# Clipping the norms of queries and keys by a reduction over pairs of columns in a fused attention and feed-forward kernel on Trainium2

## The edit

Each tile of each of the two norms gets a tile of its own with pairs of columns. GpSimd fills the second column of every pair with 1e-24 once, at the head of the stage. The sum over a head goes to the first column, and the clip is a maximum taken by a reduction over the pair, written to the old tile. In the second layer the sum waits, in addition, for the clip of the first layer on the same tile.

```diff
@@ later_layers
         ss, ln_ss, rn = ([tiles(f"{n}{i}", [P, FH]) for i in range(2)] for n in ("ss", "ln_ss", "rn"))
+        floored = [tiles(f"floored{i}", [P, FH, 2]) for i in range(2)]
@@ gpsimd
+            for tile in floored[0] + floored[1]:
+                pool.memset(tile[:, :, 1], 1.0e-24).then_inc(S("floors"), 1)
             for l in range(DEPTH):
                 pool.memset(hT[l][:, 0:1], 0.0).then_inc(S("zeroed"), 1)
@@ vector, steps nq and nk
                     wait_nth(dve, f"squares_{op[1]}", "a" + op[1], l, t)
-                    dve.tensor_reduce(ss[i][t][:], heads(sq[i][t][:]), AX.X, ALU.add).then_inc(S(f"sums_{op[1]}"), 1)
+                    if l:
+                        dve.wait_ge(S(f"clipped_{op[1]}"), NTH[op, l - 1, t] + 1)
+                    dve.tensor_reduce(floored[i][t][:, :, 0], heads(sq[i][t][:]), AX.X, ALU.add).then_inc(S(f"sums_{op[1]}"), 1)
                     dve.wait_ge(S(f"sums_{op[1]}"), NTH[step] + 1)
-                    dve.tensor_scalar(ss[i][t][:], ss[i][t][:], 1e-24, None, ALU.max).then_inc(S(f"clipped_{op[1]}"), 1)
+                    dve.wait_ge(S("floors"), 2 * QT)
+                    dve.tensor_reduce(ss[i][t][:], floored[i][t][:], AX.X, ALU.max).then_inc(S(f"clipped_{op[1]}"), 1)
```

## The computation

```python
def reference(...):                      # cut to what matters
    x = x + latent_attention(layernorm(x))
    return x + ffn(layernorm(x))         # two layers:

def l2norm(t):
    return t / jnp.clip(jnp.linalg.norm(t, axis=-1, keepdims=True), 1e-12)

def _layer(x, wqkv, qs, ksc, wo, lg, lb, w1, b1, w2, b2):   # DEPTH = 2, 8 heads of 64
    q, k, v = jnp.split(shift_token(x) @ wqkv, 3, axis=-1)
    q = l2norm(q) * qs
    k = l2norm(k) * ksc
    q, k = rotary_xpos(q, k)
    x = x + local_attention(q, k, v) @ wo
    h = layernorm(shift_token(x)) @ w1 + b1
    a, g = jnp.split(h, 2, axis=-1)
    return x + (a * gelu(g)) @ w2 + b2
```

## Baseline

| | |
|---|---|
| time, median of 3 runs | 509.43 us (507.89 to 511.32) |
| the profiled execution: its own time | 509.85 us |
| its span, slowest core (all cores) | 506.9 us (500.9 to 506.9) |
| mean granted TensorE clock of the cores | 0.932 to 0.949 |
| busy: PE, VectorE, ScalarE, GpSimd | 86%, 74%, 55%, 59% |
| chain of waits from 395 us on: VectorE sums L1321, adds of cosine and sine terms L1311 and L1317 | 5.4%, 5.6%, 6.2% of that stretch |
| the same chain: "issue" | 13.3% of that stretch |

### Profiler output for the unedited kernel

How to read it: one execution, slowest core, us unless ns; L and a number is a source line. 1 busy time by engine, 2 the same in 40 slices (tenths; PEclk the granted TensorE clock), 3 DMA queues, 4 the chain that set the end, 5 groups by cost and what they waited for, 6 DMA issues and landing times. The chain is left out here.

```text
span 506.9 us, 8130 instructions; the slowest of 8 cores (500.9 to 506.9 us)
## 1 busy us (share of the span) xinstructions
PE 433.9 (86%) x2709; PEld 314.6 (62%) x2709; DVE 375.3 (74%) x701; ACT 279.8 (55%) x580; POOL 297.7 (59%) x265
## 2 busy tenths in 40 slices
PE   1775288999999999999999999999988658897796
PEld 1533276866676775776777767777765324674486
DVE  6587977697878678778778688777522399959974
ACT  2555102465655655755746646746534347887964
POOL 1320211687888887887798788888878482004110
PEclk9997555799999999999999999999999887999998
DMA  7930000000000000134000000000000120000100
GB/s 161 240 88 2 1 0 0 1 1 1 2 0 2 1 2 1 22 91 132 7 6 1 5 5 4 6 6 1 5 7 1 52 52 1 2 1 21 32 1 16
DMA packets 14219, 12.44 MB, mean 25 GB/s; under 512 B 4726, under 2 KB 11904, under 8 KB 14116
## 3 DMA queue, kind: packets, MB, share of 16 engines
q1 hardware_dynamic: 12980, 11.35, 9.4%
q10 hardware_dynamic: 1200, 0.59, 0.5%
HBM read 10.38 MB, written 0.20 MB: 21 GB/s over the span
## 5 line engine op out<-in xcount | busy, mean ns | idle before, releaser
L807 POOL TENSOR_TENSOR psum<-psum,pr 128x712 f32<-128x712 f32 (+1 forms) x96 | 142.9, 1489 | 24.1 <-ACT pr L736 17.3
L841 DVE TENSOR_REDUCE mneg<-ps 128x1 f32<-128x768 f32 (+2 forms) x96 | 103.0, 1086 | 37.9 <-PE ps L570 37.6
L736 ACT ACTIVATE pr<-ps 128x712 f32<-128x712 f32 (+2 forms) x128 | 89.0, 695 | 65.8 <-PE ps L588 63.5
L586 PE MATMUL ps<-qL,kH 96*128 96x356 f32 (+1 forms) x128 | 48.5, 379 | 1.5 <-DVE kx L825 0.6
L788 POOL TENSOR_TENSOR kLw<-kx,kHw 96x1024 fp32r<-96x1024 f32 x16 | 38.7, 2418 | 16.9 <-ACT kHw L722 16.9
L604 PE MATMUL ps<-pr,V 128*32 128x356 f32 (+2 forms) x256 | 48.1, 440 | 0.0
L604 PE MATMUL ps<-pr,cN 128*32 128x356 f32 (+2 forms) x256 | 48.1, 440 | 0.0
L586 PEld LDWEIGHTS ps<-qL,kH 96*128 96x128 f32 x128 | 24.4, 191 | 30.2 <-issue 25.5
L588 PE MATMUL ps<-qH,kHw 98*128 98x356 f32 (+1 forms) x128 | 40.9, 319 | 0.0
L704 ACT ACTIVATE kx<-ps 32x1024 f32<-32x1024 f32 x16 | 16.3, 1017 | 44.4 <-PE ps L559 44.3
L588 PE MATMUL ps<-qH,kH 98*128 98x356 f32 (+1 forms) x128 | 40.6, 318 | 0.0
(11 more groups left out here) (269 smaller groups left out, 1147.7 us busy)
## 6 DMA issues: line engine op xcount, KB each, us to landing
wqkv<-in_w_qkv SPq DMA_DIRECT2D x1, 1536.0 KB
f_vO<-f_vN SPq DMA_DIRECT2D x10, 128.0 KB, 2.3
wk<-in_w_wink SPq DMA_DIRECT2D x1, 768.0 KB, 9.6
wselk<-in_w_selk SPq DMA_DIRECT2D x1, 768.0 KB, 6.5
w<-in_w SPq DMA_DIRECT2D x1, 682.0 KB
wq<-in_w_q SPq DMA_DIRECT2D x1, 576.0 KB, 11.2
x<-in_x SPq DMA_DIRECT2D x2, 256.0 KB, 5.8
x<-in_x ACTq DMA_DIRECT2D x2, 256.0 KB, 8.6
```

Of the source, the lines that this page charges most:

```text
L586: pe.matmul(o, kH[a][kb][0:QK, keys], qL[a][b][:, lo:], start=True, stop=False)
L736: act.activation(pr[(KT * u + i) % NPR][:, :, lo:], pair(k)[:, :, lo:NQ], ACT.Exp).then_inc(free[k], 1)
L807: pool.tensor_tensor(psum[u % 2][:, :, lo:], psum[u % 2][:, :, lo:], tile[:, :, lo:], ALU.add).then_inc(S("summed"), 1)
L841: dve.tensor_reduce(mneg[:, QT * a + j:QT * a + j + 1], pair(k)[:, :, 0:w], AX.XY, ALU.max, negate=True).then_inc(free[k], 1)
```

## Timing with the edit

Faster: a run takes 0.65% less time than it did.

The changed kernel takes 506.66 us (median of 12 runs), the kernel before, beside it, 510.76 us. The ratio is 0.9935, with a 95% interval of 0.9912 to 0.9958: 0.65% or 3.3 us less. Both medians take in executions in which the cores of one die ran longer at a lower clock, and the ratio and the 3.3 us compare the others alone, with medians of 509.43 and 506.15 us. The profiled execution took 506.06 us, with a span of 504.2 us on its slowest core, core 4; the trace of the kernel before is shown on its slowest core, core 1, unless another is named.

What follows compares the result with a forecast made beforehand. VectorE was taken to bound the second stage at the clips. Gains of 2.1 us in layer 0 and 1.5 us in layer 1 made 3.6 us, giving 505.8 us, 0.7% less, with a range of 503.2 to 508.4 us.

Steps and rivals of the forecast that it cites:

- The longest clip: Layer 0, queries of tile 0: of 4.2 us mostly not won, 0.95 us gained, scaling ending about 418.2 instead of 419.15 us.
- Two later clips of layer 0: VectorE, layer 0: two held clips give 0.57 us each, together 1.1 us.
- The clips of layer 1: VectorE, layer 1: clips at 469.01, 472.69 and 460.68 us give 0.58, 0.57 and 0.4 us; together 1.5 us.
- The clip whose gain was expected to go to the key scaling behind it: Layer 1, clip at 463.12 us: gives about nothing, since the key scaling behind it would be held instead.
- The six fills of the second columns on GpSimd: GpSimd, before its wait for the gains, where it is idle: the fills cost nothing.
- the sums of squares: VectorE, sums near 0.67 us: as reductions, not held by GpSimd's work beside them.
- the rest of the 4.2 us: Layer 0, first tile: mostly not won, as the next key scaling needs GpSimd's third add, done at 415.6 us either way.
- The other side: Strided pair reduction held like the old clip, 0.1 us more in each of 12 uses, about 510.6 us; no separate chance given.

## Review

### Why the prediction was right

**Main cause.** A maximum with a scalar on VectorE, from SBUF to SBUF, was held while GpSimd worked: the twelve clips of 128x8 numbers took 0.17 to 4.36 us, with a median of 0.74 us. The pair reduction computes the same in a form that is not held: 0.170 us in all twelve. With the scalar maximum put back, reading a strided column and writing another tile, and the pair tiles, fills and waits kept, the kernel took 509.69 us, 1.0007 of the time before, and its clips took up to 4.36 us again. With GpSimd's adds cut to 8 of 512 columns the old clip fell to a median of 0.172 us, and the old and the new clip gave the same time within its spread, 499.8 and 500.3 us. So it is GpSimd's work together with the kind of operation; not the clip in place, not the stride, not the wait for the sum.

The Trainium skill ("SBUF — State Buffer", Who interferes with whom) says that VectorE and GpSimd share one pair of ports, that `tensor_scalar` can run in a mode that takes it, and that `tensor_reduce` never contends on trn2. The two kinds of clip agree: up to 4.36 us against a constant 0.17 us. The Trainium skill also says, in the same section, that the holder keeps the pair for one whole instruction. The trace shows waits of one and of several: a clip that came up during one of GpSimd's table products was let go after 0.50 us, when the next product began, while the longest was held through two fills and three adds of 1.23 us each in a row.

**The size of the gain.** 3.6 us were forecast, 505.8 us, with a range of 503.2 to 508.4; measured were 506.66 us as the median of all 12 executions and, by the ratio, 3.3 us less (0.65%, 0.42 to 0.88). The forecast added up what each held clip would give. The terms below are read from the slowest core of each trace, and both of these ended at the lower mean clock that the last section shows; a key scaling is VectorE's product of a tile of keys with the inverse norm, and it needs GpSimd's add of the cosine and sine terms of that tile:

- The longest clip, 4.36 us: forecast as worth 0.95 us, since the key scaling that follows needs GpSimd's third add, whose end does not move. Measured 1.19 us, on all eight cores (16.1 instead of 17.3 us from GpSimd's first table product to the end of the first two scalings). With this clip alone in the new form the same 1.19 us were won there and nothing behind. The fourth add does hold the scaling, as forecast; the 0.24 us lie mostly in the two scalings behind its end, counted at 0.69 us each, 1.38 us, where in the changed kernel both were done 1.16 us after it (419.09 less 417.93 us), as records in a row overlap.
- Two later clips of layer 0: forecast 1.1 us, measured 1.14 us (38.53 us before and 37.39 us after, from the end of the first two scalings to the first sum of layer 1).
- The clips of layer 1: forecast 1.5 us, measured 1.61 us (15.67 and 14.06 us, from that sum to the scores behind the last clip). The clip whose gain was expected to go to the key scaling behind it did so: the scaling behind the new clip took 1.18 us instead of 0.69 us.
- From the last clip to the end 0.1 us is given back. The sum by the trace is 3.8 us on the slowest core, a little over the 3.3 us of the measured times.
- The six fills of the second columns on GpSimd take 0.28 us together, ahead of its wait for a DMA; they cost nothing, as forecast.
- The forecast read the sums of squares, reductions too, as never held. One of the twelve took 1.04 us: it stood behind a clip that was held for 1.12 us, started 0.08 us after it and ended with it. In the changed kernel all twelve sums take 0.67 to 0.68 us. So the reading was right of the sum itself, but not of a sum behind a held clip.

Where the rest of the 4.2 us went was shown by moving GpSimd's table products of layer 1 (2.25 us) from before its first adds to a place where it is idle: the key scalings started 2.2 us earlier and the kernel took 504.92 us, 0.9906 of the time before, against 0.9935 with the change alone; its cores ended 2.1 us sooner after GpSimd's first table product.

**The other side.** The strongest way for the forecast to fail was that the strided pair reduction is held as the old clip was, for 510.6 us. It did not come about: no clip exceeded 0.170 us. What was not foreseen is that a held clip does not always stop the operations behind it. With all clips new but the longest, that clip stopped VectorE on three cores, while on four others the operations behind it were let in, up to the two key scalings, and the key scalings ended at 16.2 us although it was held for about 5 us. The forecast took each held clip's time as lost. For the two later ones of layer 0 that was right.

### What to carry to other kernels

Where a tiny VectorE operation takes many times its shortest duration in the same trace, look at what GpSimd does beside it: if its end falls on GpSimd's ends, change the kind of the operation; its place and its stride made no difference here. Then count the gain only up to the next wait: a hold behind GpSimd's queue is often followed by a wait for that queue's result, and here 3.0 of 4.2 us went that way. Shortening that queue ahead of the needed result (2.25 us of table products moved away) was worth 0.3% more by the times and 2.1 us by the stretches of the cores.

### What the runs showed of the hardware that was not expected

**A hold can span several GpSimd instructions, or one.** Clips by a maximum with a scalar that came up 9.4 us after GpSimd's first table product ended at 13.77 us on every core, over two fills and three adds in a row without a gap; in the kernel before, one such clip came up at 9.96 us and ended at the same time. The clip ahead of it was let go sooner. Kernel before, core 1, VectorE and then GpSimd:

```profile
408.88 0.50 DVE L1323 TENSOR_SCALAR f_ss<-f_ss 128x8 f32<-128x8 f32 x1
```

```profile
408.76 2.25 POOL L1250 TENSOR_TENSOR f_tabs<-f_raw,f_gains 128x192 f32<-128x192 f32 x4
```

It ended at 409.38 us, where the first of four table products gave way to the second, although they too follow each other without a gap. No run shows what decides how long a hold lasts, so its length cannot be told from GpSimd's queue alone.

**GpSimd is slower beside VectorE as well.** GpSimd's fourth add, which took 1.23 us in the changed kernel, started 0.16 us after the first key scaling in the kernel before (416.80 us) and took 1.65 us:

```profile
416.96 1.65 POOL L1273 TENSOR_TENSOR f_turned<-f_turned,f_sines 128x512 f32<-128x512 f32 x1 [1.36 <-DVE f_sines L1317]
```

In the changed kernel this add came first, and the two key scalings, 0.69 us each at their shortest, took 2.27 us over it. That each waits for the other fits both, but no run isolated it.

**A held operation stops what follows in some cases only.** Beside a fill on GpSimd with only small adds behind it, the next operation started 0.08 us after the held clip; beside a fill with full adds behind it, it started after 4.3 us. With all clips new but the longest, on the four cores where that clip came up during the table products, at 8.65 to 9.00 us, the next operation started at 9.09 to 9.10 us, where the fills begin; on the three where it came up during the fills, at 9.16 to 9.40 us, only at the end of the hold. In the kernel before, a sum was let in behind a clip held beside the fills of 128x896, and both ended at 408.82 us:

```profile
407.70 1.12 DVE L1323 TENSOR_SCALAR f_ss<-f_ss 128x8 f32<-128x8 f32 x1
407.78 1.04 DVE L1321 TENSOR_REDUCE f_ss<-f_sq 128x8 f32<-128x512 f32 x1
```

What decides it was not settled, and no run isolated it.

**TensorE's clock at the end adds 1.1 us on some cores.** Stretch table of the kernel before, from 88 us before to the end (us, PE busy, PEld busy, DVE busy, ACT busy, POOL busy, PEclk, DMA share, GB/s), core 1 and then core 4, the last stretch of each:

```profile
491.10:507.00 15.90, 11.79 (x86) 11.16 (x84) 7.91 (x33) 6.64 (x21) 1.77 (x4) 0.89 0.04 12
```

```profile
490.50:505.30 14.80, 10.36 (x86) 9.56 (x84) 7.91 (x33) 6.55 (x21) 1.78 (x4) 1.00 0.05 13
```

Both begin at the same step, and the same 86 matmuls are busy for 11.79 us at a mean granted clock of 0.89, partly at the lower of the two levels, and 10.36 us at 1.00, the full 2.4 GHz, all the way. Ahead of the stretch both cores had been at 1.00 for 60 us, with PE busy for the same 8.9 to 10.7 us in each 12 us. The granted clock goes with the split on every core of both kernels. The kernel before shows it between its cores (86.7 and 87.8 us behind the key scalings), and so does the changed one (84.4 to 84.7 and 85.1 to 85.4 us); its size is a third of the gain that was measured.
